# Feed-forward part of a two-layer kernel: the exponential ahead of the code copy, and the dense and expert products of even tiles one step later

## The chip, the cores and the metric

The kernel runs on one core of one Trainium2 chip. The metric is the device time of one execution in microseconds (us), and the time shown is the median over several executions. The core's engines run side by side and meet only at semaphores: TensorE (PE, with its weight loads as PEld), VectorE (DVE), ScalarE (ACT), GpSimd (POOL) and SyncE, which issues the DMAs. Each engine takes its instructions strictly in the order in which the program lists them, so where an instruction stands in an engine's list decides what waits behind it.

## The reference, cut to what matters

Two layers act on x of shape (4, 512, 128). The change lies in layer 0's feed-forward part, a retrieval of experts by product keys beside a dense two-layer net:

```
q = hidden @ W_q.T                                   # 4 heads, two halves
sim = einsum(q, keys)                                # 64 keys for each half
sx, ix = top_k(sim_x, 8); sy, iy = top_k(sim_y, 8)
scores, pk = top_k(sx[..., None] + sy[..., None, :], 8)
indices = take(ix * 64 + iy, pk)                     # clipped to 512 experts by the gather
w = silu(einsum(hidden, down_embed[indices]) * softmax(scores))
experts = einsum(w, up_embed[indices])
dense = silu(hidden @ W_up.T) @ W_down.T
x = x + gb * (dense + experts)                       # hidden = modulated layer norm of x
```

Layer 1 (differential attention with 16 heads, then a mixture of 8 experts) comes after it and is not touched. All matrices are float32.

## The kernel before, in words

The 2048 tokens are 16 tiles of 128 tokens (`TILES = 16`, four for each batch element b). The feed-forward part is one loop over tile numbers n, written out once for each engine (`feed_forward_tensor`, `_scalar`, `_vector`, `_gpsimd`). No scheduler reorders anything: the order of the calls in these loops is the order on the engine. The gather of experts is replaced by dense work over all 512 experts: for each head h, `logit(n, h)` (L954) gives the score of every expert, `exp(n, h)` (L1051, ACT) its exponential into `prob[n % 3]`, and `rank(n, h)` (L947, L948) a number that tells whether the expert is among the chosen eight. `gate_of(n, h)` on DVE masks the exponential by the rank (L1244) and multiplies it by the reciprocal of the sum and by hidden times down_embed (L1246, which reads the product `GD` of `down(n)`, L929).

The steps that the change touches:

- PE `code(n)` (L936, L938): 17 small products which turn the marks of the chosen keys (`ycode`, `xcode`, made by DVE in `code_of`) into the bank `SIM`. ACT `keep_code(n)` (L1045) copies them to `codeT`; PE's `rank(n, 0)` waits for that copy.
- ACT `keep_past_gate(n)` (L1055) copies one column of `GD`.
- PE `sums(n)` (L969, L971): 33 products that add the four heads of `prob` and transpose them, after ACT's `silu(n, half)` (L1068). ACT `keep_sums(n)` (L1073) copies the result to `wT`.
- PE `dense(n)` (L961, four products) and `experts(n)` (L977, four products, which wait for `wT`): both add into the bank `OUT`.
- DVE `result(n)` (L1251, L1253): waits for `experts(n)`, scales `OUT` and adds it to x. The next `dense` waits until L1251 and L1253 are done.

The scalar activations use two function tables: the exponential's, and the one for SiLU. A table load (ACT_TABLE_LOAD) stands before the first exponential of an even step, and one before the first SiLU of an odd step. The copies L1045 and L1055 have no load of their own, whichever table is in. SiLU work for both tiles of a pair is done in the odd step, so the tile of the even step has `sums`, `dense` and `experts` at the end of the odd step, and the tile of the odd step has its own in the next even step. DVE works one tile ahead: during step n it makes the marks for n + 1 (`tops_of`, `indices_of`, `best_of`, `strike`, `code_of`). POOL subtracts and multiplies for experts past number 511 (`past_of`) and normalises (`normalised`).

Of the kernel before, what the change touches and what calls it, by code (L numbers as in the profile page):

```python
# [109 lines left out]
def build(nc, a, out):  # L110

    es = ExitStack()
    with es:
# [768 lines left out]
        TILES = B * NT  # L882
# [11 lines left out]
        def feed_forward_tensor():  # L894
            free = {"s": None, "sums": None, "out": None}

            def take(which):
                if free[which]:
                    T.wait_ge(*free[which])
# [41 lines left out]
            def rank(n, h):  # L941
                i = PH * n + h
                if h == 0:
                    T.wait_ge(ff_codeT, n + 1)
                if i >= 2:
                    T.wait_ge(ff_mask, i - 1)
                T.matmul(RANK[h % 2][:, :], codeT[n % 2][:, h // 2 * P:(h // 2 + 1) * P], sel_y[:, h % 2, :], start=True, stop=False)  # L947
                T.matmul(RANK[h % 2][:, :], codeT[n % 2][:, 2 * P:3 * P], sel_x[:, h, :], start=False, stop=True).then_inc(ff_rank, 1)  # L948
# [7 lines left out]
            def dense(n):  # L956
                b, tok = n // NT, slice(n % NT * P, (n % NT + 1) * P)
                take("out")
                T.wait_ge(ff_silu, NT * b + NT)
                for c in range(I_UP // P):  # L960
                    T.matmul(OUT[:, 0:D], gT[b % 2][:, c, tok], w_down[:, c, :], start=(c == 0), stop=False)  # L961
# [12 lines left out]
            def experts(n):  # L974
                T.wait_ge(ff_wT, n + 1)
                for c in range(EXPERTS // P):
                    last = T.matmul(OUT[:, 0:D], wT[:, c, :], up_e[:, c, :], start=False, stop=(c == 3))  # L977
                last.then_inc(ff_out, 1)
                free["out"] = (ff_res, n + 1)
# [9 lines left out]
            for n in range(TILES):  # L989
                before, after = normed_at(n)  # L990
                code(n)
                logit(n, 1)
                rank(n, 0)
                rank(n, 1)
                if n + 2 < TILES:
                    sim(n + 2)
                for h in (2, 3):
                    logit(n, h)
                    rank(n, h)
                if n % 2 == 0 and n:  # L1000
                    sums(n - 1)
                    dense(n - 1)
                    experts(n - 1)
                if before is not None:
                    turned(pre, before)
                if after is not None:
                    turned(post, after)
                for b, c in up_at(n):
                    up(b, c)
                if n + 1 < TILES:  # L1010
                    logit(n + 1, 0)
                    down(n + 1)
                if n % 2:
                    sums(n - 1)
                    dense(n - 1)
                    experts(n - 1)
            dense(TILES - 1)
            sums(TILES - 1)
            experts(TILES - 1)
# [3 lines left out]
        def feed_forward_scalar():  # L1023

            def silu_up(b, c):
                A.wait_ge(ff_up, NT * b + c + 1)
                if b >= 2:
                    A.wait_ge(ff_out, NT * (b - 1))
                A.activation(gT[b % 2][:, c, :], (SUMS, OUT)[c % 2][:, :], ACT.Silu).then_inc(ff_silu, 1)

            def keep_sim(n):
                A.wait_ge(ff_sim, n + 1)
                if n >= 2:
                    A.wait_ge(ff_best, n - 1)
                A.activation(sim[n % 2].rearrange("p g k -> p (g k)"), SIM[:, :], ACT.Copy).then_inc(ff_simk, 1)

            def exps(n):
                A.wait_ge(ff_best, n + 1)
                A.activation(ebest, ebest, ACT.Exp).then_inc(ff_ebest, 1)
                A.wait_ge(ff_apart, n + 1)  # L1040
                A.activation(epair, epair, ACT.Exp).then_inc(ff_epair, 1)

            def keep_code(n):
                A.wait_ge(ff_turned, n + 1)
                A.activation(codeT[n % 2], SIM[:, 0:3 * P], ACT.Copy).then_inc(ff_codeT, 1)  # L1045

            def exp(n, h):
                A.wait_ge(ff_logit, PH * n + h + 1)
                if h == 0 and n >= 3:
                    A.wait_ge(ff_sums, n - 2)  # L1050
                A.activation(prob[n % 3][:, h, :], LOGIT[h % 2][:, :], ACT.Exp, bias=negbest[n % 2][:, h:h + 1]).then_inc(ff_prob, 1)  # L1051

            def keep_past_gate(n):
                A.wait_ge(ff_gd, n + 1)
                A.activation(past_gate[n % 2][:, :], GD[:, EXPERTS - 1:EXPERTS], ACT.Copy).then_inc(ff_past_gate, 1)  # L1055

            def silu_past(n):
                A.wait_ge(ff_zpast, n + 1)
                A.wait_ge(ff_past_gate, n + 1)
                if n >= 2:  # L1060
                    A.wait_ge(ff_sums, n - 1)
                A.activation(zpast[n % 2], zpast[n % 2], ACT.Silu, scale=past_gate[n % 2][:, 0:1],
                             accum_out=past_sum[n % 2][:, P - 1:P]).then_inc(ff_past, 1)

            def silu(n, half):
                A.wait_ge(ff_z, PH * n + PH)
                part = prob[n % 3][:, 2 * half:2 * half + 2, :].rearrange("p h e -> p (h e)")
                A.activation(part, part, ACT.Silu).then_inc(ff_w, 1)  # L1068

            def keep_sums(n):  # L1070
                A.wait_ge(ff_sums, n + 1)
                A.wait_ge(ff_out, n)
                A.activation(wT.rearrange("p c t -> p (c t)"), SUMS[:, :], ACT.Copy).then_inc(ff_wT, 1)  # L1073

            keep_sim(0)
            for c in range(I_UP // P):
                silu_up(0, c)
            keep_sim(1)
            exps(0)
            for n in range(TILES):  # L1080
                keep_code(n)
                keep_past_gate(n)
                exp(n, 0)
                exp(n, 1)
                exp(n, 2)
                if n + 1 < TILES:
                    exps(n + 1)
                exp(n, 3)
                if n % 2 == 0:
                    if n:  # L1090
                        keep_sums(n - 1)
                    if n + 2 < TILES:
                        keep_sim(n + 2)
                else:
                    silu_past(n - 1)
                    silu(n - 1, 0)
                    silu(n - 1, 1)
                    for b, c in up_at(n):
                        silu_up(b, c)
                    if n + 2 < TILES:  # L1100
                        keep_sim(n + 2)
                    silu_past(n)
                    silu(n, 0)
                    keep_sums(n - 1)
                    silu(n, 1)
            keep_sums(TILES - 1)
            yield
# [48 lines left out]
        def feed_forward_vector():  # L1156
# [91 lines left out]
            def result(n):  # L1248
                b, t = n // NT, n % NT
                V.wait_ge(ff_out, n + 1)  # L1250
                dve.did(V.tensor_tensor(gated[:, :], OUT[:, 0:D], modB[0][:, b, 1, :], ALU.mult))  # L1251
                dve.settle()
                V.tensor_tensor(x[:, b, t, :], x[:, b, t, :], gated[:, :], ALU.add).then_inc(ff_res, 1)  # L1253
# [7 lines left out]
            for n in range(TILES):  # L1261
                before, after = normed_at(n)
                more = n + 1 < TILES
                if more:
                    tops_of(n + 1)
                if before is not None:
                    statistics(pre, before)
                if after is not None:
                    V.wait_ge(ff_res, NT * after + NT)
                    statistics(post, after)  # L1270
                if more:
                    at = indices_of(n + 1)
                if n % 2 == 0 and n:
                    result(n - 2)
                gate_of(n, 0)
                if more:
                    cast = best_of(n + 1, *at)
                gate_of(n, 1)
                if more:
                    strike(n + 1)  # L1280
                gate_of(n, 2)
                gate_of(n, 3)
                if more:
                    code_of(n + 1, cast)
                if n % 2 == 0 and n:
                    result(n - 1)
                if before is not None:
                    keep_before(before)
                if after is not None:
                    keep_after(after)  # L1290
# [781 lines left out]
```

## Time and profile before

| | us |
|---|---|
| median of 3 runs (1266.6, 1266.9, 1271.66) | 1266.9 |
| the profiled execution | 1270.37 |
| its span, first to last instruction | 1269.0 |
| PE busy in the span | 1142.0 |
| DVE busy | 933.2 |
| ACT busy | 643.9 |
| POOL busy | 456.0 |

The profiled execution is 3.5 us above the median; what lies outside its span is 1.4 us. A profile lists for each engine when it was busy, and for each instruction how long the engine stood idle before it and which instruction released it. Busy shares of the whole span mix stages with different limits, so the feed-forward stage (about 176 to 455 us after the start) is read from its own rows. [...]

### The profile page before, as it was taken

The page shows a single profiled execution, that of the slowest core. Times are in us where ns is not written, and L with a number is a line of the kernel's source. Part 1 is how long each engine was busy: PE and PEld are TensorE (multiplying, and loading weights), DVE is VectorE, ACT ScalarE, POOL GpSimd, SP SyncE. Part 2 cuts the span into 40 slices and gives each one's busy share as a digit, 9 for nine tenths or more (in the row PEclk, how much of TensorE's full clock was granted, in tenths as well). Part 3 has the DMA queues.
Part 4 walks back from the last instruction along what each step waited for, and adds up shares of the span by engine and source line. Part 5 has one row for each costly group of instructions (what it writes and reads, how often), then busy time and mean ns, then how long its engine had stood idle before and what let it go on. Part 6 is the DMA issues. An engine that isn't in the chain of part 4 may idle for free.

```text
span 1269.0 us, 21995 instructions
## 1 busy us (share of the span) xinstructions
PE 1142.0 (90%) x7102; PEld 783.2 (62%) x7102; DVE 933.2 (74%) x3272; ACT 643.9 (51%) x1668; POOL 456.0 (36%) x720
## 2 busy tenths in 40 slices
PE   0967768999998858999999999999999999999997
PEld 0866725556665645666666666666666666655776
DVE  1596878999999538877777767777777778756667
ACT  0220035555554415666666666666666676664441
POOL 0326232333322114443434444343344455333310
PEclk9998888999998979999999999999999999999999
DMA  9100030000000000000000000000000000000000
GB/s 269 36 1 1 1 100 1 1 1 1 2 1 1 1 0 1 2 1 1 2 1 1 2 1 1 1 2 2 1 1 1 2 1 2 2 1 3 9 10 15
DMA packets 19952, 15.26 MB, mean 12 GB/s; under 512 B 2432, under 2 KB 18816, under 8 KB 19712
## 3 DMA queue, kind: packets, MB, share of 16 engines
q1 hardware_dynamic: 19840, 13.86, 3.8%
q8 instruction: 59, 0.97, 0.3%
q14 instruction: 53, 0.43, 0.1%
HBM read 12.81 MB, written 1.05 MB: 11 GB/s over the span
## 4 chain that ended last, share of the span: by engine, by line
PE 71%; DVE 16%; issue 6%; ACT 3%; POOL 3%; DMA 1%; SPq 1%; DVEq 0%; POOLq 0%; ACTq 0%
PE bank L1456 12%; PE bank L1450 12%; PE bank L1486 11%; PE bank L1407 8%; PE bank L1755 4%; PE bank L1776 4%; PE bank L969 3%; PE bank L1427 3%; PE bank L1435 3%; DVE prob L1244 2%; DVE xm_e L719 1%; ACT prb L1510 1%; PE bank L954 1%; PE bank L936 1%; DVE moe L1950 1%
## 5 line engine op out<-in xcount | busy, mean ns | idle before, releaser
L1536 POOL TENSOR_SCALAR prb<-prb,rnorm 128x512 f32<-128x512 f32 (+3 forms) x512 | 272.1, 551 | 375.9 <-DVE rnorm L1610 375.9
L1510 ACT ACTIVATE prb<-prb,negmax 128x512 f32<-128x512 f32 (+3 forms) x512 | 280.4, 549 | 112.9 <-DVE negmax L1592 112.9
L1592 DVE CUSTOM_DVE_ANT_0 prb<-bank,mask 128x512 f32<-128x512 f32 (+3 forms) x512 | 218.7, 484 | 23.6 <-PE bank L1450 23.6
L1456 PE MATMUL bank<-ident,prb 128*128 128x128 f32 x1280 | 171.5, 278 | 7.2 <-POOL prb L1536 3.4
L1456 PEld LDWEIGHTS bank<-ident,prb 128*128 128x128 f32 x1280 | 140.0, 142 | 39.8 <-issue 24.8
L1450 PE MATMUL bank<-kT,qT 64*128 64x512 f32 (+3 forms) x1024 | 160.6, 451 | 0.2 <-DVE negmax L1592 0.2
L1486 PE MATMUL bank<-prbT,vv 128*64 128x512 f32 (+3 forms) x1024 | 151.9, 439 | 0.0
L1518 ACT ACTIVATE prbT<-bank 128x512 f32<-128x512 f32 x128 | 76.5, 597 | 113.1 <-PE bank L1456 113.1
L1601 DVE COPY prbT<-bank 128x512 f32<-128x512 f32 x128 | 88.5, 691 | 36.3 <-PE bank L1456 34.0
L1486 PEld LDWEIGHTS bank<-prbT,vv 128*64 128x64 f32 x1024 | 63.4, 136 | 83.0 <-issue 83.0
L1450 PEld LDWEIGHTS bank<-kT,qT 64*128 64x128 f32 x1024 | 90.6, 186 | 28.4 <-issue 11.9
L1510 ACT ACTIVATION_READ_ACCUMULATOR prb<-prb,negmax 128x1 f32 x512 | 95.5, 187 | 0.0
L969 PEld LDWEIGHTS bank<-ident,prob 128*128 128x128 f32 x512 | 64.0, 205 | 12.1 <-issue 5.7
L1813 ACT ACTIVATE h<-bank,eb1T 128x512 f32<-128x512 f32 x64 | 43.7, 686 | 53.3 <-PE bank L1755 53.1
L969 PE MATMUL bank<-ident,prob 128*128 128x128 f32 x512 | 65.2, 289 | 4.9 <-ACT prob L1068 4.2
L954 PE MATMUL bank<-mpair,hT 128*128 128x512 f32 x128 | 68.0, 613 | 0.9 <-ACT prob L1051 0.9
L1950 DVE SCALAR_TENSOR_TENSOR moe<-bank,wde,moe 128x128 f32<-128x128 f32 x128 | 44.8, 350 | 28.5 <-PE bank L1776 24.5
L1755 PE MATMUL bank<-hTm,ew 128*128 128x512 f32 x128 | 60.9, 606 | 1.9 <-ACT h L1813 1.9
L1776 PEld LDWEIGHTS bank<-ew2R,h 128*128 128x128 f32 x512 | 58.9, 192 | 4.8 <-issue 4.3
L1244 DVE SCALAR_TENSOR_TENSOR prob<-bank,prob 128x512 f32<-128x512 f32 x64 | 43.7, 683 | 23.0 <-ACT prob L1051 20.4
L1577 DVE TENSOR_TENSOR attn<-attn,bank 128x512 f32<-128x512 f32 x28 | 19.2, 687 | 55.8 <-PE bank L1435 55.8
L1776 PE MATMUL bank<-ew2R,h 128*128 128x128 f32 x512 | 59.7, 276 | 0.0
(427 smaller groups left out, 2043.4 us busy)
## 6 DMA issues: line engine op xcount, KB each, us to landing
x<-in_x SPq DMA_DIRECT2D x2, 512.0 KB, 6.6
ew2T<-in_ew2T SPq DMA_DIRECT2D x1, 1024.0 KB, 9.1
ew<-in_ew SPq DMA_DIRECT2D x1, 1024.0 KB, 5.5
wq<-in_Wq SPq DMA_DIRECT2D x2, 512.0 KB, 5.2
wk<-in_Wk SPq DMA_DIRECT2D x2, 512.0 KB, 7.5
wv<-in_Wv SPq DMA_DIRECT2D x1, 1024.0 KB, 8.2
out<-res SPq DMA_DIRECT2D x16, 64.0 KB, 1.5
wmod<-in_wmod SPq DMA_DIRECT2D x2, 384.0 KB, 6.5
```

Source lines behind the costliest of these rows:

```text
L954: T.matmul(LOGIT[h % 2][:, :], tokens(n), mpair[:, h, :, :].rearrange("p i j -> p (i j)"), start=True, stop=True).then_inc(ff_logit, 1)
L969: last = T.matmul(SUMS[:, c * P:(c + 1) * P], prob[n % 3][:, h, c * P:(c + 1) * P], ident[:, :], start=(h == 0), stop=(h == PH - 1 and c < 3))
L1407: last = T.matmul(into[:, :], left[:, j % 4, :], right, start=(n == 0), stop=(n == 2))
L1450: last = T.matmul(s_of(j, s, i, qc), q[r, qc * P:(qc + 1) * P], k[r, 0:(qc + 1) * P], start=True, stop=True)
L1456: last = T.transpose(into[:, at + (qc - kc) * P:at + (qc - kc + 1) * P], prb[j % 2][:, i, p_at[qc] + kc * P:p_at[qc] + (kc + 1) * P], iden ...
L1486: last = T.matmul(BO[DH * i:DH * i + DH, kc * P:S], vv[j // 4 % 2][:, kc, (2 * g + i) % 4, mp, :], prbT[:, i, pt_at[kc]:pt_at[kc] + (NT - ...
L1510: A.activation(v, v, ACT.Exp, scale=-1.0, bias=negmax[j % 2][:, place[qc], i:i + 1], accum_out=rowsum[j % 2][:, place[qc], i:i + 1]).then_ ...
L1536: last = G.tensor_scalar(v, v, rnorm[j % 2][:, place[qc], i:i + 1], 1.0, ALU.mult, ALU.mult)
L1592: V.tensor_tensor_reduce(prb[j % 2][:, i, p_at[qc]:p_at[qc] + (qc + 1) * P], s_of(j, s, i, qc), mask[:, (NT - 1 - qc) * P:S], 1.0, LARGEST ...
L1601: V.tensor_copy(prbT[:, part // 2, pt_at[1]:pt_at[1] + 4 * P], TURN_BANK[part][:, :]).then_inc(at_ptv, 1)
L1755: T.matmul(F01[j % 2][:, :], ew1[:, j // HC, (j % HC) * P:(j % HC + 1) * P], hTm[b % 2], start=True, stop=True).then_inc(mx_up, 1)
L1776: last = T.matmul(bank[2 + t % 2 * 4 + e // 4][:, (e % 4) * D:(e % 4 + 1) * D], h1[b % 2][:, e * HC + c, t * P:(t + 1) * P], ew2R[:, e, c, ...
```

## The change

Three edits. On ACT, `exp(n, 0)` is issued ahead of `keep_code(n)` and `keep_past_gate(n)` instead of behind them, in every step. On PE, `dense` and `experts` of an even tile leave the end of the odd step and stand in the next even step, behind `rank(n, 1)`; for the last even tile they stay where they were. On DVE, `result(n - 2)` of an even step moves from ahead of `gate_of(n, 0)` to behind `best_of(n + 1)`. No instruction is added or removed. Line numbers behind the first edit grow by 3.

```
@@ feed_forward_tensor @@
                 rank(n, 0)
                 rank(n, 1)
+                if n % 2 == 0 and n:
+                    dense(n - 2)
+                    experts(n - 2)
                 if n + 2 < TILES:
                     sim(n + 2)
...
                 if n % 2:
                     sums(n - 1)
-                    dense(n - 1)
-                    experts(n - 1)
+            dense(TILES - 2)
+            experts(TILES - 2)
             dense(TILES - 1)
@@ feed_forward_scalar @@
             for n in range(TILES):
+                exp(n, 0)
                 keep_code(n)
                 keep_past_gate(n)
-                exp(n, 0)
                 exp(n, 1)
@@ feed_forward_vector @@
-                if n % 2 == 0 and n:
-                    result(n - 2)
                 gate_of(n, 0)
                 if more:
                     cast = best_of(n + 1, *at)
+                if n % 2 == 0 and n:
+                    result(n - 2)
                 gate_of(n, 1)
```

PE, from the end of step 1 into step 2 (the same piece comes at each of the seven even steps from 2 to 14); L969 and L971 are `sums(0)`, L936 and L938 `code(2)`, L954 `logit(2, 1)`, L947 and L948 the ranks, L961 `dense(0)`, L977 `experts(0)`, L922 `sim(4)`:

```order
 L969 MATMUL bank<-ident,prob_104 128x128 x16
 L971 MATMUL bank<-ident,past_sum 128x128
+L936 MATMUL bank<-rank_ident,ycode 128x128 x16
+L938 MATMUL bank<-identb,xcode 128x128
+L954 MATMUL bank<-mpair,hT_91 128x512
+L947 MATMUL bank<-sel_y,codeT_108 128x512
+L948 MATMUL bank<-sel_x,codeT_108 128x512
+L947 MATMUL bank<-sel_y,codeT_108 128x512
+L948 MATMUL bank<-sel_x,codeT_108 128x512
 L961 MATMUL bank<-w_down,gT_115 128x128 x4
 L977 MATMUL bank<-up_e,wT 128x128 x4
```

The eight products of `dense` and `experts` now stand behind the code, one logit and two ranks.

ACT, the same place, before (`silu(1, 1)` is the last row of step 1):

```order
L1073 ACTIVATE wT<-bank 128x512
L1068 ACTIVATE prob_105<-prob_105 128x1024
L1045 ACTIVATE codeT_108<-bank 128x384
L1055 ACTIVATE past_gate<-bank 128x1
L1051 ACT_TABLE_LOAD
L1051 ACTIVATE prob_106<-bank,negbest 128x512 x3
```

and now:

```order
L1076 ACTIVATE wT<-bank 128x512
L1071 ACTIVATE prob_105<-prob_105 128x1024
L1054 ACT_TABLE_LOAD
L1054 ACTIVATE prob_106<-bank,negbest 128x512
L1048 ACTIVATE codeT_108<-bank 128x384
L1058 ACTIVATE past_gate<-bank 128x1
L1054 ACTIVATE prob_106<-bank,negbest 128x512 x2
```

The table load moved with the exponential: it stands ahead of the code copy now.

DVE, inside step 4, before (L1251 and L1253 are `result(2)`, L1244 and L1246 `gate_of(4, 0)` and `gate_of(4, 1)`, L1198 to L1207 `best_of(5)`):

```order
L1251 TENSOR_TENSOR gated<-bank,modB_60 128x128
L1253 TENSOR_TENSOR x<-x,gated 128x128
L1244 SCALAR_TENSOR_TENSOR prob_104<-bank,prob_104 128x512
L1246 SCALAR_TENSOR_TENSOR prob_104<-prob_104,rsum,bank 128x512
L1198 MAX best<-pair 128x8 x4
L1202 CAST topf<-topi 128x64
L1206 TENSOR_SCALAR negbest<-best 128x4
L1207 TENSOR_TENSOR ebest<-best 128x32
L1244 SCALAR_TENSOR_TENSOR prob_104<-bank,prob_104 128x512
```

and now:

```order
L1247 SCALAR_TENSOR_TENSOR prob_104<-bank,prob_104 128x512
L1249 SCALAR_TENSOR_TENSOR prob_104<-prob_104,rsum,bank 128x512
L1201 MAX best<-pair 128x8 x4
L1205 CAST topf<-topi 128x64
L1209 TENSOR_SCALAR negbest<-best 128x4
L1210 TENSOR_TENSOR ebest<-best 128x32
L1254 TENSOR_TENSOR gated<-bank,modB_60 128x128
L1256 TENSOR_TENSOR x<-x,gated 128x128
L1247 SCALAR_TENSOR_TENSOR prob_104<-bank,prob_104 128x512
```

The two small instructions of `result(2)` moved from ahead of the first gate to between the first and the second.

## Rows read from the trace of the kernel before

**Rows 1.** Busy time in steps 8 and 9: stretch, us, PE, PEld, DVE, ACT, POOL, clock, DMA.

```profile
312.92:346.25 33.33, 30.62 (x185) 20.18 (x184) 30.19 (x127) 17.91 (x32) 11.92 (x16) 1.00 0.01 1
```

**Rows 2.** Order of time, PE, steps 7 and 8; start us, us, instruction, [idle before <-releaser].

```profile
305.41 1.12 PE L929 MATMUL bank<-downT,hT 128*128 128x512 f32 x2 [1.15 <-DVE prob L1246]
...
310.39 1.06 PE L961 MATMUL bank<-w_down,gT 128*128 128x128 f32 x8
311.28 1.12 PE L977 MATMUL bank<-up_e,wT 128*128 128x128 f32 x8
312.23 1.15 PE L936 MATMUL bank<-rank_ident,ycode 128*128 128x128 bf16 x16
...
314.19 0.38 PE L947 MATMUL bank<-sel_y,codeT 128*128 128x512 bf16 x1
...
315.06 1.02 PE L922 MATMUL bank<-msim,hT 128*128 128x512 f32 x2
...
319.19 0.39 PE L947 MATMUL bank<-sel_y,codeT 128*128 128x512 bf16 x1 [0.69 <-DVE prob L1244]
...
327.43 1.13 PE L936 MATMUL bank<-rank_ident,ycode 128*128 128x128 bf16 x16
```

**Rows 3.** Order of time, ACT, end of step 7 and start of step 8.

```profile
311.08 1.05 ACT L1068 ACTIVATE prob<-prob 128x1024 f32<-128x1024 f32 x1
...
313.48 0.49 ACT L1045 ACTIVATE codeT<-bank 128x384 bf16<-128x384 f32 x1 [1.35 <-PE bank L938]
...
314.05 1.28 ACT L1051 ACT_TABLE_LOAD   x1
315.35 1.26 ACT L1051 ACTIVATE prob<-bank,negbest 128x512 f32<-128x512 f32 x2
```

**Rows 4.** Order of time, DVE, from the end of step 7 to the start of step 9.

```profile
312.90 0.27 DVE L1251 TENSOR_TENSOR gated<-bank,modB 128x128 f32<-128x128 f32 x1
313.21 0.31 DVE L1253 TENSOR_TENSOR x<-x,gated 128x128 f32<-128x128 f32 x1
316.24 0.69 DVE L1244 SCALAR_TENSOR_TENSOR prob<-bank,prob 128x512 f32<-128x512 f32 x1 [2.72 <-ACT prob L1051]
...
318.35 0.18 DVE L1207 TENSOR_TENSOR ebest<-best 128x32 f32<-128x32 f32 x1
...
327.14 0.69 DVE L1253 TENSOR_TENSOR x<-x,gated 128x128 f32<-128x128 f32 x1
...
331.52 0.67 DVE L1244 SCALAR_TENSOR_TENSOR prob<-bank,prob 128x512 f32<-128x512 f32 x1
```

**Rows 5.** Order of time, POOL, step 8.

```profile
318.61 0.62 POOL L1125 TENSOR_TENSOR epair<-pair,best 128x256 f32<-128x256 f32 x1 [2.96 <-DVE ebest L1207]
...
327.07 0.62 POOL L1140 TENSOR_TENSOR zpast<-zpast,rsum 128x256 f32<-128x256 f32 x1 [0.83 <-DVE rsum L1235]
```

**Rows 6.** Order of time, ACT and DVE, step 15.

```profile
430.69 0.49 ACT L1045 ACTIVATE codeT<-bank 128x384 bf16<-128x384 f32 x1 [4.43 <-PE bank L938]
...
432.14 0.69 DVE L1244 SCALAR_TENSOR_TENSOR prob<-bank,prob 128x512 f32<-128x512 f32 x1 [1.55 <-PE bank L948]
```

**Rows 7.** Order of time, PE: the first work behind three gaps elsewhere in the program.

```profile
404.73 2.07 PE L929 MATMUL bank<-downT,hT 128*128 128x512 f32 x2 [2.86 <-DVE prob L1246]
...
485.87 2.78 PE L1456 MATMUL bank<-ident,prb 128*128 128x128 f32 x12 [1.92 <-POOL prb L1536]
...
1146.42 1.12 PE L1755 MATMUL bank<-hTm,ew 128*128 128x512 f32 x2 [1.93 <-ACT h L1813]
```

**Rows 8.** Stretches behind those gaps: us, PE busy, granted clock, DMA.

```profile
404.00:410.80 6.80, 6.07 (x22) 0.50 0.00 1
...
485.95:489.30 3.35, 3.08 (x14) 0.50 0.00 0
489.40:492.80 3.40, 3.40 (x24) 1.00 0.00 0
...
1146.40:1149.80 3.40, 3.38 (x11) 1.00 0.02 5
```

More of the change, by code:

```diff
@@ L994, in feed_forward_tensor @@
                 rank(n, 1)
+                if n % 2 == 0 and n:
+                    dense(n - 2)
+                    experts(n - 2)
                 if n + 2 < TILES:
@@ L1014, in feed_forward_tensor @@
                     sums(n - 1)
-                    dense(n - 1)
-                    experts(n - 1)
+            dense(TILES - 2)
+            experts(TILES - 2)
             dense(TILES - 1)
@@ L1080, in feed_forward_scalar @@
             for n in range(TILES):
+                exp(n, 0)
                 keep_code(n)
                 keep_past_gate(n)
-                exp(n, 0)
                 exp(n, 1)
@@ L1272, in feed_forward_vector @@
                     at = indices_of(n + 1)
-                if n % 2 == 0 and n:
-                    result(n - 2)
                 gate_of(n, 0)
@@ L1277, in feed_forward_vector @@
                     cast = best_of(n + 1, *at)
+                if n % 2 == 0 and n:
+                    result(n - 2)
                 gate_of(n, 1)
```

## The prediction

> **What bounds the kernel now.** I read the busy times of one stretch first, then the engines in order of time. The stretch is one pair of steps, even step 8 with odd step 9, and the feed-forward part is such pairs, 33.3 us each [rows 1]. The reader sees there that PE has 30.6 and DVE 30.2 us of work, ACT 17.9 and POOL 11.9: two engines are nearly full, so what counts is the ring of waits between them. In order of time the ring is this. DVE gates four heads of step 8 and four of step 9 without a pause, and PE's `down` waits for its last gate at 305.41, one pair earlier [rows 2]. Behind it come `sums`, `dense`, `experts` and `code(8)` at 312.23 [rows 2]. ACT waits for the code (1.35 us), copies it at 313.48, then loads the table and has `exp(8, 0)` from 315.35 [rows 3]. DVE, idle for 2.72 us, starts the first gate at 316.24 [rows 4], and the ring closes. DVE's 2.72 us are the one large hole on either engine; PE's own holes in the pair (0.69 and 1.15 shown) [rows 2] are only the waits for DVE inside the ring.
>
> **First edit and PE's move, up to the first gate of an even step.** PE comes to 310.39 as before. `dense` took 0.89 there (310.39 to 311.28) and `experts` 0.95 (to 312.23) [rows 2]. These 1.84 us leave, so the code starts at 310.39. Code and one logit take 1.96 (312.23 to 314.19) [rows 2], so PE would come to `rank(8, 0)` at 312.35. ACT is not ready: SiLU ends at 311.08 + 1.05 = 312.13 [rows 3], and the load now comes next, 1.28, then `exp(8, 0)`, half of 1.26 = 0.63 [rows 3], so the code copy starts at about 314.05 (before: 313.48). From copy to rank it is 0.71 (313.48 to 314.19) [rows 2, 3]: rank at 314.76. From copy to gate, where nothing else holds the gate, it is 1.45 (430.69 to 432.14) [rows 6]: gate at 315.50. That is **0.74 us earlier** than 316.24. The order is no longer copy, load, exponential, but the rank has become the last thing that the gate waits for.
>
> [...]
>
> **The DVE move.** `result(6)` filled part of the hole before and cost nothing. Behind `best_of` it lies inside DVE's unbroken stretch and costs its full time. L1251 takes 0.31 to the next start; L1253 took 0.31 at 313.21 and 0.69 at 327.14 [rows 4], where POOL's subtract-and-multiply ran beside it (327.07) [rows 5]. So the bounds are 0.62 and 1.00. POOL's `epair` starts 0.26 after `ebest` and runs 0.62 [rows 4, 5], right on top of the new place, so I take 1.00. Does it wait for PE? Rank at 314.76, four rank products 0.87 (314.19 to 315.06), `dense` 0.89, `experts` 1.12 to its end [rows 2]: 317.64. DVE comes there at 315.50 + (318.35 - 316.24) + 0.18 = 317.79 [rows 4]. It is just in time, with 0.15 us to spare. So the second gate comes 1.00 - 0.74 = **0.26 us later** per even step (bounds 0.12 earlier and 0.26 later), seven steps: +1.8 us.
>
> **PE's move inside the even step.** Before, from rank to `code(9)` it was 327.43 - 314.19 = 13.24 us. The new 1.84 come in; the 0.69 wait at 319.19 [rows 2] and about 0.4 of smaller waits on ACT and DVE go. So `code(9)` stands at 314.76 + 13.24 + 1.84 - 1.1 = 328.75, 1.3 us later. DVE's gate of step 9 has rank at 328.75 + 1.96 and comes 0.74 behind it: possible at 331.45. DVE gets there at 331.52 + 0.26 = 331.78 [rows 4]. The cover holds, by some 0.2 to 0.3 us; if it goes, each further us of PE costs a us. Later in the odd step PE waits 1.15 us for DVE as before, and the pair starts level. In step 15 DVE waits for PE already (1.55 us) [rows 6], and I put +0.4 there: one pair's shift, less the `sim` that step 14 lacks.
>
> **PE's new hole and its clock.** PE now stands idle between 312.35 and 314.76. A product's end comes about 0.2 us behind its issue, so a row will show some 2.2 us. In the feed-forward part the steady pairs have no gap over 1.15 [rows 2], and the clock of the pair read here is 1.00 throughout [rows 1]. Elsewhere, a gap of 2.86 was followed by a clock of 0.50, and so was one of 1.92; one of 1.93 was not [rows 7, 8]. So gaps near 2 us sometimes cost the clock, and 2.2 is longer than the two near ones. [...] Behind the 1.92 gap, with PE full of work, the clock was low for 3.35 us and full again in the next row [rows 8]; behind the 2.86 gap it was low for 6.8 [rows 8]. I take the first, since PE here is full behind the gap too. It loses half of 3.4 = 1.7 us of work, of which 0.2 is cover: **1.5 us a fall**, on the ring, since `result(6)` waits for `experts(6)` with no slack and `rank(9, 0)` for the code. Bounds are 0 and 3.2. How often is the weak number: two of the three gaps fell, and I take two thirds of seven steps, 4.7 falls, +7.0 us.
>
> [...]
>
> **Sum.** 1.8 + 0.4 + 7.0 = 9.2 us. On the profiled execution: span 1269.0 to 1278.2, time 1270.4 to 1279.6. That execution is 3.5 us above the median; on the median, 1266.9 + 9.2 = 1276.1. I say 1275: rows of neighbours on an engine overlap a little, so that the 1.00 is high by about 0.1 in each of seven steps.
>
> **Rivals.** (a) The clock never falls, as behind the gap of 1.93: 1266.9 + 2.2 = 1269.1, and down to 1266.9 - 0.8 + 0.4 = 1266.5 if `result` costs 0.62. This is the case on the other side, not slower; it decides if PE's rows behind the hole keep their full-clock durations. For it: one of three gaps. (b) The edits pay: gates earlier by 0.74 with `result` free. It would need `result` to find another hole on DVE; there is none between the gates. 7 x 0.74 = 5.2 less: 1262. (c) The low clock lasts 6.8 us, or comes in all seven steps: 4.7 x 3.2 = 15 or 7 x 1.5 = 10.5, with 2.2: 1280 to 1284. [...]
>
> **How the numbers follow.** Forecast 0.50, (a) 0.33, (b) 0.03, (c) 0.10, (d) 0.04. A measurement tells about 0.5% = 6.3 us from no change. The forecast is over that with five falls and under it with four or fewer with small terms: I count 0.39 of its 0.50 as slower. With (c) and (d) slower is 0.53, same 0.44, faster 0.03. The range 1265.5 to 1281 leaves out (b), half of (c) and little else; its lower end is (a)'s lower value less 1 us for the scatter of the runs shown.
>
> **What would show it.** On ACT in even steps: load, exponential, code copy, each behind the other with no idle. On DVE: the first gate released by PE's L948, 2.3 to 2.5 us idle ahead of it instead of 2.72; L1256 at 0.69; the gate of the odd step without idle where the clock held. On PE: 2.2 us idle before L947 in seven even steps, granted clock of 0.50 behind four or five of them, `dense` there at twice its time. I am wrong if the clock is 1.00 in all pairs (then a), or if a pair without a fall differs from 33.3 us by more than 0.3.

## The result, and the profile after

The changed kernel takes 1274.26 us (median of 13 runs, 1270.36 to 1280.33); the kernel before, run beside it and counted with the runs shown earlier, 1265.25 us (13 runs, 1262.83 to 1272.07). The ratio is 1.0063, with a 95% interval of 1.0043 to 1.0083: the change costs 0.4 to 0.8%, some 8 us (the medians differ by 9.0). The prediction was 1275.0, 8.1 us above the 1266.9 that it started from.

The page of the changed kernel; DVE's and ACT's work is as before within 0.3%. The span is only 3.8 us longer: the execution profiled before the change was one of the longer ones of its kernel, 3.5 us above the median.

```profile
span 1272.8 us, 21995 instructions
...
PE 1138.1 (89%) x7102; PEld 784.3 (62%) x7102; DVE 935.5 (74%) x3272; ACT 643.5 (51%) x1668; POOL 455.1 (36%) x720
```

Pairs of steps are best measured from the code of one even step to that of the next. In the kernel before, the code of step 6 starts here, and that of step 8 at 312.23 [rows 2]: 33.34 us.

```profile
278.89 1.14 PE L936 MATMUL bank<-rank_ident,ycode 128*128 128x128 bf16 x16
```

In the changed kernel, the stretches from the code of step 6 to 8, 8 to 10 and 10 to 12 (us from the start, length, then PE, PEld, DVE, ACT and POOL busy, granted clock as a share of full speed, DMA):

```profile
280.70:315.38 34.68, 31.65 (x184) 21.55 (x183) 30.33 (x128) 17.80 (x32) 11.82 (x15) 0.95 0.00 1
315.38:349.02 33.64, 30.16 (x185) 20.36 (x183) 30.52 (x128) 17.91 (x32) 11.83 (x15) 1.00 0.01 1
349.02:383.67 34.65, 31.62 (x184) 21.53 (x183) 30.32 (x127) 17.81 (x32) 11.83 (x15) 0.95 0.00 1
```

There are two kinds of pair here: the one with a clock of 1.00 takes 33.6 us, those with 0.95 take 34.7. PE in order of time shows why. First an even step in which the clock held (step 8, columns as in [rows 2]):

```profile
315.38 1.16 PE L936 MATMUL bank<-rank_ident,ycode 128*128 128x128 bf16 x16
...
319.56 0.39 PE L947 MATMUL bank<-sel_y,codeT 128*128 128x512 bf16 x1 [2.05 <-ACT codeT L1048]
...
320.44 1.05 PE L961 MATMUL bank<-w_down,gT 128*128 128x128 f32 x8
321.33 1.06 PE L977 MATMUL bank<-up_e,wT 128*128 128x128 f32 x8
...
333.45 1.13 PE L936 MATMUL bank<-rank_ident,ycode 128*128 128x128 bf16 x16
```

and then step 10, where the clock fell at the end of an equal hole:

```profile
353.20 0.61 PE L947 MATMUL bank<-sel_y,codeT 128*128 128x512 bf16 x1 [2.06 <-ACT codeT L1048]
...
354.88 1.88 PE L961 MATMUL bank<-w_down,gT 128*128 128x128 f32 x8
356.59 1.06 PE L977 MATMUL bank<-up_e,wT 128*128 128x128 f32 x8
```

All seven even steps from 2 on have the hole, 2.05 to 2.07 us, released by ACT's code copy. Behind four of them (steps 2, 4, 6 and 10) the granted clock is 0.50 for 3.4 us; behind the other three it is 1.00. One of each kind, and the other low ones:

```profile
216.64:220.05 3.41, 3.41 (x17) 0.50 0.00 0
250.78:254.19 3.41, 3.41 (x17) 0.50 0.00 0
284.91:288.32 3.41, 3.41 (x13) 0.50 0.00 0
318.00:322.00 4.00, 2.44 (x19) 1.00 0.01 2
353.18:356.59 3.41, 3.39 (x13) 0.50 0.00 0
```

What a fall does to DVE, which sets the ring, is seen between its first gate and its second. Step 12, without a fall:

```profile
388.60 0.69 DVE L1247 SCALAR_TENSOR_TENSOR prob<-bank,prob 128x512 f32<-128x512 f32 x1 [3.48 <-PE bank L948]
...
390.71 0.18 DVE L1210 TENSOR_TENSOR ebest<-best 128x32 f32<-128x32 f32 x1
390.81 0.28 DVE L1254 TENSOR_TENSOR gated<-bank,modB 128x128 f32<-128x128 f32 x1
391.13 0.61 DVE L1256 TENSOR_TENSOR x<-x,gated 128x128 f32<-128x128 f32 x1
391.66 0.68 DVE L1247 SCALAR_TENSOR_TENSOR prob<-bank,prob 128x512 f32<-128x512 f32 x1
```

Step 10, with one:

```profile
354.38 0.69 DVE L1247 SCALAR_TENSOR_TENSOR prob<-bank,prob 128x512 f32<-128x512 f32 x1 [2.75 <-PE bank L948]
...
357.69 0.29 DVE L1254 TENSOR_TENSOR gated<-bank,modB 128x128 f32<-128x128 f32 x1 [1.02 <-PE bank L977]
358.01 0.29 DVE L1256 TENSOR_TENSOR x<-x,gated 128x128 f32<-128x128 f32 x1
358.22 0.68 DVE L1247 SCALAR_TENSOR_TENSOR prob<-bank,prob 128x512 f32<-128x512 f32 x1
```

From gate to gate it is 2.21 us before (316.24 to 318.45, 0.10 behind the start of `ebest` [rows 4]), 3.06 now, and 3.84 with a fall: `result` waits 1.02 us for `experts`. In step 10 `experts` itself has its normal 1.06 us; it comes late because the ranks and `dense` ahead of it ran at half speed (`dense` to `experts` 1.71 us instead of 0.89). The first gate is late for the same reason: 5.36 us behind the start of the code (349.02 to 354.38) instead of the 4.93 of step 12.

The order on ACT is what the change says, with nothing idle between (step 12):

```profile
384.37 1.05 ACT L1071 ACTIVATE prob<-prob 128x1024 f32<-128x1024 f32 x1
385.44 1.28 ACT L1054 ACT_TABLE_LOAD   x1
386.73 0.69 ACT L1054 ACTIVATE prob<-bank,negbest 128x512 f32<-128x512 f32 x1
387.32 0.48 ACT L1048 ACTIVATE codeT<-bank 128x384 bf16<-128x384 f32 x1
```

### The profile page after: what moved, and what is told of

It is laid out like the page before. It is cut to its first block, busy times and chain, and to the rows that moved or that the text cites. A ratio compares the mean times of both kernels' runs of the same rounds, so it can differ in the third digit from the quotient of the medians.

```text
span 1272.8 us, 21995 instructions
## 1 busy us (share of the span) xinstructions
PE 1138.1 (89%) x7102; PEld 784.3 (62%) x7102; DVE 935.5 (74%) x3272; ACT 643.5 (51%) x1668; POOL 455.1 (36%) x720
## 4 chain that ended last, share of the span: by engine, by line
PE 70%; DVE 16%; issue 7%; ACT 4%; POOL 2%; DMA 1%; SPq 1%; DVEq 0%; POOLq 0%; ACTq 0%
PE bank L1459 12%; PE bank L1453 12%; PE bank L1489 11%; PE bank L1410 8%; PE bank L1758 4%; PE bank L1779 4%; PE bank L1430 3%; PE bank L969 3%; PE bank L1438 3%; DVE prob L1247 2%; ACT prb L1513 1%; DVE xm_e L719 1%; PE bank L954 1%; DVE moe L1953 1%; DVE topi L1195 1%
## 5 line engine op out<-in xcount | busy, mean ns | idle before, releaser
L1054 ACT ACTIVATE prob<-bank,negbest 128x512 f32<-128x512 f32 x64 | 44.0, 687 | 71.1 <-PE bank L954 71.1
L969 PEld LDWEIGHTS bank<-ident,prob 128*128 128x128 f32 x512 | 61.5, 198 | 11.8 <-issue 5.7
L954 PE MATMUL bank<-mpair,hT 128*128 128x512 f32 x128 | 67.2, 607 | 0.0
L969 PE MATMUL bank<-ident,prob 128*128 128x128 f32 x512 | 62.8, 283 | 4.5 <-ACT prob L1071 4.2
```

The costliest lines, as they stand in the source:

```text
L954: T.matmul(LOGIT[h % 2][:, :], tokens(n), mpair[:, h, :, :].rearrange("p i j -> p (i j)"), start=True, stop=True).then_inc(ff_logit, 1)
L969: last = T.matmul(SUMS[:, c * P:(c + 1) * P], prob[n % 3][:, h, c * P:(c + 1) * P], ident[:, :], start=(h == 0), stop=(h == PH - 1 and c < 3))
```

## The experiments

Two theories are to be told apart. Theory A is the prediction's: the edits by themselves nearly cancel in the ring, and the loss is the clock that falls behind the new hole. Theory B: the clock is a by-product, and the new places of `dense`, `experts` and `result` cost the time, whatever the clock does. Each run was timed beside the kernel before; ratios are to that, with their 95% interval.

**Filling the hole (filler).** The changed kernel with this ahead of `rank(n, 0)` in even steps:

```
+            def keep_warm(n):
+                T.wait_ge(ff_mask, PH * n - 1)
+                for _ in range(8):
+                    T.matmul(RANK[0][:, :], identb[:, :], sel_y[:, 0, :], start=True, stop=True)
...
+                if n % 2 == 0 and n:
+                    keep_warm(n)
                 rank(n, 0)
```

> The changed kernel with eight extra 128x512 bf16 products (identity times sel_y, result overwritten by the next rank) on TensorE ahead of rank(n, 0) in each of the seven even steps from 2 on, in the 2.05 us hole there. They leave the output as it is. Theory A (ring plus clock): the hole shrinks to under 0.5 us, the granted clock stays 1.00 behind it in all seven steps, pairs take about 33.6 us like the pair without a fall (33.64) and none 34.65; the time is about 0.28 x 7 = 2 us above the kernel before, some 1268, ratio 1.001 to 1.003. Theory B (the clock is a by-product; the loss sits in the new places of dense, experts and result): the same time as the changed kernel, ratio about 1.006. Added work itself could only make it slower: above 1.006 would mean that the eight products overrun the hole.

Measured: 1266.83 us, ratio 1.0012 (0.9994 to 1.0030). The hole in step 6 is 0.34 us, and the clock is 1.00 in all of steps 2 to 13:

```profile
278.32 1.67 PE L953 MATMUL bank<-sel_y,identb 128*128 128x512 bf16 x7
280.34 0.39 PE L947 MATMUL bank<-sel_y,codeT 128*128 128x512 bf16 x1 [0.34 <-ACT codeT L1055]
```

```profile
276.16:309.44 33.28, 31.69 (x191) 21.14 (x191) 30.51 (x128) 17.80 (x32) 11.82 (x15) 1.00 0.00 1
343.07:376.35 33.28, 31.70 (x190) 21.13 (x191) 30.49 (x127) 17.81 (x32) 11.83 (x15) 1.00 0.00 1
```

1.7 us more of work in each even step made the kernel faster: by 7.4 us between the medians (1274.26 to 1266.83), by some 6.5 us if each ratio is taken to its own kernel before. The two intervals, 1.0043 to 1.0083 and 0.9994 to 1.0030, do not touch. Theory B is out: everything but the hole is in its new place, and the loss is gone.

All pairs of the three traces, from the code of one even step to that of the next, in us ("low" marks a stretch of clock 0.50 in the pair):

| even step | before | changed | filler |
|---|---|---|---|
| 2 | 32.63 | 34.22, low | 32.57 |
| 4 | 33.33 | 34.68, low | 33.29 |
| 6 | 33.34 | 34.68, low | 33.28 |
| 8 | 33.36 | 33.64 | 33.63 |
| 10 | 33.34 | 34.65, low | 33.28 |
| 12 | 35.34, low | 33.97, low | 32.36 |

In step 8, the one pair of the changed kernel without a fall, changed kernel and filler agree within 0.01 us: the added products cost and gain nothing where the clock holds. The expectation of 33.6 for every pair had been read from this step, which is 0.35 longer than its neighbours in the filler too. Where the clock fell, the difference is 1.65, 1.39, **1.40** and 1.37 us: that is the price of a fall, 5.8 us for the four. In step 3, behind the first of them, DVE also waits 0.32 us for PE, the only one of the four where it does.

Step 12 is another matter. Its low clock comes in step 13, behind the old gap ahead of `down(13)`: 2.86 us wide and 6.8 us of low clock in the kernel before [rows 7, 8], 2.69 us and 3.4 us in the changed one, 2.68 us and none in the filler. So a part of what tells two executions apart lies outside the new hole, and the width of a gap alone does not decide whether the clock falls.

How many falls a typical run has can be estimated from the mean granted clock that is on record for each run. Its median is 0.968 in the changed kernel, and 0.975 both in filler and in the kernel before beside it. A difference of 0.007 over 1270 us is 17.8 us at half clock, which at 3.41 us each is 5.2 falls; the medians of the times give 7.4 / 1.40 = 5.3, the ratios 4.6. Within the changed kernel the mean clock goes from 0.974 to 0.963, and the longest runs are among those with the lowest. The 13 runs spread over 10 us, but the kernel before spreads over 9.2 us as well: the new falls did not make the time visibly less steady.

**The third edit alone (dve_only).**

```
-                if n % 2 == 0 and n:
-                    result(n - 2)
                 gate_of(n, 0)
                 if more:
                     cast = best_of(n + 1, *at)
+                if n % 2 == 0 and n:
+                    result(n - 2)
                 gate_of(n, 1)
```

> The kernel before with the third edit alone: result(n - 2) behind best_of(n + 1). Theory A: in the place of before it lay in DVE's 2.72 us hole and was free; here it costs its whole 0.86 us, as between the first and second gate of the changed kernel (3.07 us against 2.21), seven times: +6 us, ratio 1.004 to 1.006, and DVE's hole ahead of the first gate grows by about 0.6 us. TensorE's gaps stay at 1.2 us and under and its clock at 1.00. Theory B (DVE has slack and result is free anywhere): no change, ratio 1.000.

Measured: 1274.29 us, ratio 1.0073 (1.0049 to 1.0097), above the range given, though the interval reaches into it. The same pair:

```profile
277.21:311.40 34.19, 30.55 (x183) 20.22 (x183) 30.51 (x127) 17.91 (x32) 11.83 (x16) 1.00 0.00 1
```

34.19 - 33.34 = 0.85 us, the 0.86 expected; seven of them are 6 us. The other pairs of the trace agree (0.84 to 0.86, step 8 1.17), and the low clock is not the reason for the rest: the median of the mean clock is 0.975, as in the kernel before beside it. Where the remaining 2 to 3 us come from stays open. In the changed kernel, then, the new place of `result` does cost its 6 us; the earlier gate pays them back, as the filler's pairs show. One thing more is in this run. PE's hole ahead of `rank(n, 3)`, where it waits for DVE's second gate, grew to 1.5 us in each even step (step 2):

```profile
217.34 0.39 PE L947 MATMUL bank<-sel_y,codeT 128*128 128x512 bf16 x1 [1.53 <-DVE prob L1244]
```

No clock fell behind any of these seven holes (1.53 to 1.58 us); behind the holes of 2.05 us it fell four times in seven.

**The first edit alone (act_only, act_only_again).**

```
             for n in range(TILES):
+                exp(n, 0)
                 keep_code(n)
                 keep_past_gate(n)
-                exp(n, 0)
```

> The kernel before with the first edit alone: exp(n, 0), and with it the table load, ahead of the code copy. Theory A: the copy is held by the exponential (about 0.6 us later than the code is ready), the gate comes 0.6 to 0.74 us earlier than in the kernel before, result stays free in DVE's hole, and TensorE's hole ahead of rank(n, 0) is about 0.5 us, so that the clock stays at 1.00. -0.65 x 7 = -4.5 us, ratio 0.996 to 0.997. Theory C (the load ahead of the copy is what costs the time in the changed kernel): +2 us or more, ratio over 1.002.

> The first edit alone once more, beside the two kernels below on one chip. Theory A expects what its first run showed: steady pairs of steps at 32.42 us against 33.33 in the kernel before, no low clock in them, ratio 0.996 to 0.998.

Measured: 1261.91 us, ratio 0.9973 (0.9955 to 0.9990), and again, 1263.94 us, 0.9956 (0.9935 to 0.9977). Faster than both kernels. The pair takes 32.43 us (32.44 the second time), 0.91 less than before, more than the 0.65 expected:

```profile
275.81:308.24 32.43, 30.07 (x183) 20.36 (x184) 30.21 (x127) 17.93 (x33) 11.95 (x16) 1.00 0.00 1
```

```profile
310.79 0.38 PE L948 MATMUL bank<-sel_x,codeT 128*128 128x512 bf16 x1 [0.47 <-ACT codeT L1045]
```

Here `dense` and `experts` still run while ACT loads its table, and PE's hole, ahead of the ranks of step 8, is 0.47 us.

**The change without its first edit (pe_and_dve).** The diff is that of the change, less the lines of `feed_forward_scalar`.

> The changed kernel without the first edit: dense and experts behind rank(n, 1) and result behind best_of, but the code copy ahead of the table load and exp(n, 0) as before. Theory A: the copy starts as soon as SiLU is done, so TensorE's hole ahead of rank(n, 0) falls from 2.05 to about 0.5 us and no clock falls; the first gate waits for the exponential again and comes about 1.3 us earlier than in the kernel before, less 0.86 for result: -0.4 x 7 = -3 us, ratio 0.997 to 0.999. Theory B (the new places of dense, experts and result cost the time, whatever the clock does): ratio about 1.005.

Measured: 1267.28 us, ratio 0.9995 (0.9974 to 1.0016); the upper part of the expected range is inside the interval, the rest is not excluded. The pair:

```profile
276.24:308.98 32.74, 30.21 (x183) 20.18 (x184) 30.52 (x128) 17.70 (x32) 11.84 (x15) 1.00 0.00 1
```

0.60 us less than before, with no fall. Seven times 0.60 would be 4.2 us, and the median hardly moved. The runs are of two kinds: eight at 1267 to 1270 us with a mean clock of 0.971, four at 1261 to 1264 us with 0.974 to 0.976, where the median of the kernel before is 0.975. So low clock elsewhere in the program hides the gain, and the pair is the better measure. Beside the filler's 33.28 this says what the first edit is worth **on top of** the other two: +0.54 us, and with a fall +1.94, whereas alone it is worth -0.91. Moving PE's work out of the way makes ACT's code copy the last thing that is waited for, and the first edit puts a table load and an exponential ahead of just that copy.

**The load ahead of the copy, the exponential behind it (warm_exp).** The kernel before, with an exponential of one column:

```
+                if n % 2 == 0 and n:
+                    A.activation(exp_dot[:, :], exp_dot[:, :], ACT.Exp, scale=0.0)
                 keep_code(n)
                 keep_past_gate(n)
                 exp(n, 0)
```

> The kernel before with one added instruction: in even steps from 2 on, ScalarE does a 128x1 exponential of zeros before the code copy, so that the table load stands ahead of the copy as in the first edit, but the 0.6 us exponential exp(n, 0) stays behind it. Theory A (what the first edit gains is only that the load runs while TensorE is still busy; the exponential ahead of the copy is itself a cost): copy about 0.35 us earlier than with the first edit, gate about 0.35 us earlier, steady pairs at 32.05 to 32.2 us, ratio 0.995 to 0.997. Rival (what counts is that the exponential is done early): the gate waits for exp(n, 0) and pairs stay at 32.4 or above, ratio 0.997 to 0.998.

Measured: 1260.70 us, ratio 0.9929 (0.9906 to 0.9951), the lowest ratio of all, below the range expected, though its interval overlaps those of act_only_again and pair_result. The times before in this set were higher too (median about 1271), so the ratio and not the difference to 1265 counts. ACT and DVE's first gate in step 6, and the pair:

```profile
273.25 1.28 ACT L1084 ACT_TABLE_LOAD   x1
274.55 0.20 ACT L1084 ACTIVATE exp_dot<-exp_dot 128x1 f32<-128x1 f32 x1
274.65 0.47 ACT L1047 ACTIVATE codeT<-bank 128x384 bf16<-128x384 f32 x1
```

```profile
276.04 0.69 DVE L1248 SCALAR_TENSOR_TENSOR prob<-bank,prob 128x512 f32<-128x512 f32 x1 [1.43 <-PE bank L950]
```

```profile
273.34:305.39 32.05, 30.07 (x183) 20.41 (x184) 30.20 (x127) 17.77 (x34) 11.93 (x16) 1.00 0.00 1
```

32.05 against 32.43, inside the 32.05 to 32.2 expected: the gain of the first edit is the load's place beside PE's work, and the exponential ahead of the copy was a cost. The rival, pairs of 32.4 or above, is out. DVE's hole went from 2.72 [rows 4] to 1.43 us.

**One result for two tiles (pair_result).** PE's move as in the change, the code copy as before, and no `result` between the gates:

```
-                take("out")
+                half = n % 2 * D
+                if n % 2 == 0:
+                    take("out")
...
-                    T.matmul(OUT[:, 0:D], gT[b % 2][:, c, tok], w_down[:, c, :], start=(c == 0), stop=False)
+                    T.matmul(OUT[:, half:half + D], gT[b % 2][:, c, tok], w_down[:, c, :], start=(c == 0), stop=False)
...
-                if n % 2 == 0 and n:
-                    result(n - 2)
                 gate_of(n, 0)
```

with `result(n - 1)` scaling and adding 2 x 128 columns.

> The second edit (dense and experts of an even tile behind rank(n, 1)) with the code copy ahead of the exponential as before, and the two results of a pair of tiles done as one at the end of the even step: the odd tile's products go to the next 128 columns of the bank OUT, and VectorE scales and adds 2 x 128 columns at once. Theory A: the 0.86 us that result costs between two gates is gone, some 0.3 us come back because the merged instructions are longer: steady pairs at 32.74 - 0.86 + 0.3 = 32.2 us, no gap over 1.2 us and no low clock in the steady pairs, ratio 0.993 to 0.996. Rival (the place of dense and experts costs time by itself, through TensorE's later code of the odd step): pairs at 32.7 or above, ratio 0.998 or more.

Measured: 1262.49 us, ratio 0.9938 (0.9915 to 0.9961). The pair and the merged result:

```profile
276.42:308.45 32.03, 29.89 (x183) 20.37 (x184) 29.83 (x125) 17.70 (x32) 11.85 (x15) 1.00 0.00 1
```

```profile
291.36 0.39 DVE L1256 TENSOR_TENSOR gated<-bank,modB 128x256 f32<-128x256 f32 x1
291.78 0.69 DVE L1259 TENSOR_TENSOR x<-x,gated 128x256 f32<-128x256 f32 x1
```

Twice the columns took hardly longer: 0.39 us against 0.26 to 0.29, and 0.69 against the 0.69 of L1253 at 327.14 [rows 4], where POOL worked beside it (327.07 [rows 5]) as here (291.58, for 0.61). PE's move was sound; what it lacked was a place for `result` that costs little. The rival of this run, that the later code of the odd step costs time by itself, is out: the pair is 1.31 us shorter than before.

## Why the prediction was right, step by step

| step | predicted | measured |
|---|---|---|
| PE's hole ahead of `rank(n, 0)` | some 2.2 us | 2.05 to 2.07, seven times |
| released by | ACT's code copy | the same |
| first gate, from the code's start | 5.11 us | 4.93 (step 12), 5.36 with a fall (step 10) |
| `result` between the gates | 1.00 (0.62 to 1.00) | 0.85 (3.06 - 2.21) |
| edits without a fall, a pair | +0.26 (-0.12 to +0.26) | -0.06 (filler, 33.28 - 33.34); step 8 +0.28 |
| steps 14 and 15 | +0.4 | -0.3 (filler) |
| low clock behind a hole | 3.4 us | 3.41, four times |
| cost of a fall | 1.5 us | 1.37 to 1.40, once 1.65 |
| falls | 4.7 of 7 | 4 of 7 in the trace, 4.6 to 5.3 estimated for a typical run |
| all of it | +9.2, said +8.1 | +8.0 (1.0063) |

The row on steps 14 and 15 is taken from `code(14)` to the first product of layer 1's part, 408.71 to 464.21 in the filler and 414.27 to 468.25 before, less the 1.84 us by which the code now starts earlier; both have 6.8 us of low clock around a gap of 4.24 us in step 15 and, around the last two gaps ahead of layer 1's part (6.53 and some 5.25 us), 9.6 us before and 10.1 in the filler.

The prediction put a product's end 0.2 us behind its issue, and so made 2.41 us of idle time (312.35 to 314.76) into a row of 2.2. In the traces the last product of a group ends 0.17 us behind the point where the next starts or could start: `dense` of the kernel before at 310.39 + 1.06 = 311.45, with `experts` from 311.28 [rows 2]; in step 8 of the changed kernel the logit at 316.43 + 1.08 = 317.51, where code and logit, at the 1.96 us of before, are through at 315.38 + 1.96 = 317.34. The row of 2.05 at 319.56 counts from 317.51.

The mechanism was right in its parts: the chain that is waited for, the hole, the clock, and `experts` arriving late for `result` behind products at half speed. The prediction had also said that it would be wrong if a pair without a fall differed from 33.3 us by more than 0.3. The filler's pairs keep to that (33.28 and 33.29), all but step 8's, 33.63 there and 33.64 in the changed kernel, which just misses it. The cover in the even step held where the clock did: the code of step 9 comes 18.07 us behind that of step 8 (315.38 to 333.45), where 17.04 us passed before from PE's arrival at 310.39 [rows 2]; 1.03 later, 1.3 predicted, and no wait on DVE's side.

Two terms were mis-sized, and both the same way. First, the gate. The prediction took 0.71 us from copy to rank out of 313.48 and 314.19 [rows 2, 3]. That was not the copy's latency: in the kernel before PE was still busy with a logit until 314.19, and nothing was held up by the copy. With nothing else in the way it is 0.53 (387.32, the copy of step 12, to the rank at 387.85), and from copy to gate 1.28, where the prediction took 1.45 from step 15 [rows 6]; in step 15 too the rank was held by PE's own work. A distance between two rows is a latency only where the second had nothing else to wait for. Second, `result`, 0.85 us for the 1.00: its parts were added up without their overlap (0.08 us at either end in step 12: 390.71 + 0.18 against 390.81, 391.13 + 0.61 against 391.66), which the prediction took off only at the very end, and L1256 took 0.61 instead of 0.69. Together they make +1.8 us of the sum into about -0.4.

The falls term, 7.0 us, was called the weak number. Its price came from one row near enough in kind (a gap of 1.92 us with PE full behind it [rows 7, 8]) and was right within 0.15. Its count rested on three gaps and was lucky to be as good: a gap of 2.68 us in the filler had no fall behind it. That the total came out at 8.0 is luck in part, too: the ring was 2.2 us too dear and steps 14 and 15 0.7, and the four falls of the trace make 5.8 us. A fifth, as the mean clocks suggest, would make it 7.2; the rest is not located.

The 0.04 given to (d) was for a standstill of ACT around the load in its new place, and no run shows one: in the trace after, the exponential starts 0.01 us behind the load's end (385.44 + 1.28 to 386.73), as it did 0.02 us behind it before [rows 3]. The clock fell behind one hole of 2.05 to 2.07 us in a pair; the shorter waits of the kernel before, 0.69 and 1.15 us, left it at 1.00 [rows 1, 2].

Rival (a), no falls, was the one to fear: the filler shows what it would have given, a ratio of 1.0012. Rival (b), a gain, exists as well, but not in this combination: the first edit pays alone, PE's move pays with one result for two tiles, and together the edits do not. PE's move without any change to `result` was not run.

## What to carry to other kernels

Before moving work off an engine's path, ask what that work was covering: here 1.84 us of TensorE's products hid a table load on ScalarE, and two edits that each took time off the ring cancelled because both spent the same cover. A hole of about 2 us on TensorE in a stage where it is otherwise full can cost more than itself, through the clock: here four of seven did, at 1.4 us each. Filling it paid here, and no hole of 1.5 us had a low clock behind it. A function's table can be brought in early by a one-column call, 0.1 us on ScalarE's path here, without moving the real one.

## What the runs showed that I had not expected

Added products made a kernel faster: 8 in each even step, 6.5 to 7.4 us less in all. And in the kernels where `result` stands between the gates (the changed one, filler, dve_only, pe_and_dve), one pair, that of step 8, takes some 0.35 us more than its neighbours in each trace (33.64 for 33.28, 34.53 for 34.19, 33.10 for 32.74); the first gate of that step starts 0.35 us later behind its releaser than in other steps. It comes at the same place each time and is absent in act_only, warm_exp and pair_result (32.41, 32.02 and 32.03 us for that pair). POOL's normalisation is not what singles it out: in the filler it stands 2.0 us behind the code in step 4 as in step 8, and only step 8 is late. The cause stays open.
